# Own rows of a graph attention layer: summed on ScalarE and VectorE instead of TensorE

### What is the reference?

```python
# x: 8192 x 128; adj: 8192 x 8192, 0/1, about 8 ones in a row
h = relu(layernorm(x));  x = x + L0(h, adj)       # first layer: cosine attention
h = relu(layernorm(x));  x = x + L1(h, adj)       # second layer, where the change is

def L1(node_features, adjacency_matrix, W, b_W, a_vec, b_a):
    h = node_features @ W.T + b_W
    a1, a2 = a_vec[:128], a_vec[128:]
    e = (h @ a1)[:, None] + (h @ a2)[None, :] + b_a[0]
    e = where(e > 0, e, 0.2 * e)
    scores = where(adjacency_matrix > 0, e, -9e15)
    return softmax(scores, axis=1) @ h
```

### Which lines change?

ScalarE multiplies each gathered own row by its weight into `diag`, which now holds scaled rows in a ring of three. VectorE adds the five, scales the sum and adds it to the residual. The sum of weights comes from the exponential's accumulator. TensorE multiplies the chunks alone, 128 columns instead of 130. The ring of chunks has 33 places instead of 28, and GpSimd waits for the last reader of the place that it fills, instead of for the tile seven back.

```diff
--- before.py
+++ after.py
@@ -75,7 +75,7 @@
     SLOTS = K + MOST
     PAIRED = [(end - first) for first, end in SPAN]
     AT1, MASKS1 = 8, 10
-    GR1, CR1 = 7, 28
+    GR1, CR1 = 7, 33
     RN, ONE = D, D + 1
     ROW = D + 2
     CODE, ID, OFF, REC = D, D + S, D + S + 1, D + S + 2
@@ -437,8 +437,9 @@
         rest = [h2[:, p, :] for p in range(2)]
         ends = cand[:, :, :, :].rearrange("p a r s -> p (a r s)")[:, 0:T].rearrange("p (q u) -> p q u", u=QT)
         assert pos[0] - g_at <= (GR * K + CR) * ROW + CR * REC
-        negm, share = sb("negm", [P, 2]), sb("share", [P, 2])
+        negm, share, total = sb("negm", [P, 2]), sb("share", [P, 2]), sb("total", [P, 4])
         T_ps, WT_ps, out_ps = (ps[0], ps[1], ps[6], ps[7]), ps[2:4], ps[4:6]
+        own_sum = Wc[:, 1, :]
         on_diag = [prod[p][:, 0:MOST, :] for p in range(2)]
         mean_ps = ps[5]
 
@@ -490,6 +491,10 @@
 
             return 16 * sum(len(GIVEN[v % QT]) for v in range(t % GR, t + 1, GR))
 
+        def last_reader(g):
+
+            return max(v for v in range(T) if g - C * (v // QT) in range(*SPAN[v % QT]))
+
         def window(t):
 
             (first, n), g = span(t), GIVEN[t % QT]
@@ -531,13 +536,15 @@
             second.all_stored(pool)
             for t in range(T):
                 (h, u), q = divmod(t, QT), t % GR1
-                if t >= GR1:
-                    pool.wait_ge(s_pv1, t - GR1 + 1)
+                if C * h + GIVEN[u][-1] >= CR1:
+                    pool.wait_ge(s_pv1, last_reader(C * h + GIVEN[u][-1] - CR1) + 1)
                 for c in GIVEN[u]:
                     pool.indirect_dma_start(
                         out=GS[:, (C * h + c) % CR1, :], out_offset=None, in_=tab1,
                         in_offset=bass.IndirectOffsetOnAxis(ap=idx_shared[:, h, c:c + 1], axis=0),
                         bounds_check=None).then_inc(s_gs[u], 16)
+                if t >= GR1:
+                    pool.wait_ge(s_dg1, t - GR1 + 1)
                 for s in range(K):
                     pool.indirect_dma_start(
                         out=GO[q][:, s, :], out_offset=None, in_=tab1,
@@ -569,15 +576,13 @@
                 last.then_inc(s_tr1, 1)
 
             def weighted(t):
-                p, q, h, (first, n) = t % 2, t % GR1, t // QT, span(t)
-                pe.wait_ge(s_dg1, t + 1)
+                p, h, (first, n) = t % 2, t // QT, span(t)
                 pe.wait_ge(s_WT, 2 * t + 2)
                 if t >= 2:
                     pe.wait_ge(s_rows1, t - 1)
-                for s in range(K + n):
-                    lhs = diag[p][:, s, :] if s < K else WT[p][:, s - K, :]
-                    rhs = GO[q][:, s, :] if s < K else GS[:, (C * h + first + s - K) % CR1, :]
-                    last = nc.tensor.matmul(out_ps[p][:, 0:ROW], lhs, rhs, start=s == 0, stop=s == K + n - 1)
+                for c in range(n):
+                    last = nc.tensor.matmul(out_ps[p][:, 0:D], WT[p][:, c, :], GS[:, (C * h + first + c) % CR1, 0:D],
+                                            start=c == 0, stop=c == n - 1)
                 last.then_inc(s_pv1, 1)
 
             edge_scores(0)
@@ -604,13 +609,13 @@
             def own_weights(t):
                 p, (first, n) = t % 2, span(t)
                 act.wait_ge(s_sc, t + 1)
+                if t >= DR:
+                    act.wait_ge(s_rows1, t - DR + 1)
                 nc.scalar.activation(sc[p][:, 0:K + n * P], sc[p][:, 0:K + n * P], ACT.Exp,
-                                     bias=negm[:, p:p + 1]).then_inc(s_ex1, 1)
+                                     bias=negm[:, p:p + 1], accum_out=total[:, t % 4:t % 4 + 1]).then_inc(s_ex1, 1)
                 act.wait_ge(s_ex1, t + 1)
-                if t >= 2:
-                    act.wait_ge(s_pv1, t - 1)
                 for s in range(K):
-                    last = nc.scalar.activation(diag[p][:, s, :], ident[:, :], ACT.Copy, scale=sc[p][:, s:s + 1])
+                    last = nc.scalar.activation(diag[t % DR][:, s, :], GO[t % GR1][:, s, 0:D], ACT.Copy, scale=sc[p][:, s:s + 1])
                 last.then_inc(s_dg1, 1)
 
             for t in range(AT1):
@@ -638,11 +643,15 @@
                 link(nc.vector.scalar_tensor_tensor(out=rest[p], in0=meanb[:, :], scalar=none_all[:, t:t + 1],
                                                     in1=res[:, t, :], op0=ALU.mult, op1=ALU.add))
                 link.add(nc.vector.tensor_tensor(rest[p], rest[p], bias[:, :], ALU.add))
-                dve.wait_ge(s_pv1, t + 1)
+                dve.wait_ge(s_dg1, t + 1)
                 d = share[:, p:p + 1]
-                link(nc.vector.tensor_scalar(d, out_ps[p][:, ONE:ONE + 1], none_all[:, t:t + 1], None, ALU.add))
+                link.add(nc.vector.tensor_reduce(own_sum[:, :], diag[t % DR][:, :, :].rearrange("p s c -> p c s"), AX.X, ALU.add))
+                link(nc.vector.tensor_scalar(d, total[:, t % 4:t % 4 + 1], none_all[:, t:t + 1], None, ALU.add))
                 link(nc.vector.reciprocal(d, d))
                 link(nc.vector.tensor_tensor(d, d, some_all[:, t:t + 1], ALU.mult))
+                link(nc.vector.scalar_tensor_tensor(out=rest[p], in0=own_sum[:, :], scalar=d, in1=rest[p],
+                                                    op0=ALU.mult, op1=ALU.add))
+                dve.wait_ge(s_pv1, t + 1)
                 if t >= 4:
                     dve.wait_ge(s_out[t % 4], 16 * (t // 4))
                 nc.vector.scalar_tensor_tensor(out=outb[t % 4], in0=out_ps[p][:, 0:D], scalar=d, in1=rest[p],
```

### What did one profiled run look like?

The page is one execution under the profiler, slowest core; times in us unless marked ns, Lnnn a source line. Parts: engine busy times, 40 slices in busy tenths (PEclk is TensorE's granted clock), DMA queues, the critical chain, the costliest instruction groups (busy, mean ns, idle before and its releaser), DMA issues.

```text
span 1596.2 us, 21638 instructions
## 1 busy us (share of the span) xinstructions
PE 1065.1 (67%) x5729; PEld 807.2 (51%) x5729; DVE 1048.8 (66%) x4249; ACT 964.9 (60%) x2795; POOL 1096.1 (69%) x1121
## 2 busy tenths in 40 slices
PE   6977778778778777787867256555445545556556
PEld 4654556555555555555556155454444444445455
DVE  6995788878887888878786245445445445545445
ACT  5663877787777868877778554454444454444433
POOL 2246776777767767666764577777777777777774
PEclk9997998899998999989887577777887788777778
DMA  9999999999999999999922222222222222222222
GB/s 364 420 386 393 392 398 402 395 367 397 401 367 387 400 402 373 401 400 402 400 69 48 47 57 57 59 58 58 59 59 58 57 58 60 56 58 59 57 59 44
DMA packets 90471, 358.41 MB, mean 225 GB/s; under 512 B 23653, under 2 KB 36328, under 8 KB 57576
## 3 DMA queue, kind: packets, MB, share of 16 engines
q1 hardware_dynamic: 49128, 277.05, 43.6%
q0 software_dynamic: 34304, 71.42, 17.3%
q10 hardware_dynamic: 6912, 8.52, 1.5%
HBM read 344.18 MB, written 12.72 MB: 224 GB/s over the span
## 4 chain that ended last, share of the span: by engine, by line
POOL 49%; issue 19%; DMA 15%; PE 8%; DVE 6%; ACT 3%; SPq 0%; POOLq 0%; ACTq 0%; DVEq 0%
POOL arena L542 19%; POOL arena L537 13%; DMA arena<-in_adj_dram 11%; POOL arena L965 10%; POOL arena L973 7%; DMA arena<-tab,idx_shared 4%; PE ps L1027 2%; PE ps L580 1%; ACT prod L1215 1%; PE ps L1062 1%; PE ps L1050 1%; DMA tab<-arena 1%; PE ps L1008 1%; PE ps L1064 1%; DVE norm L1379 1%
## 5 line engine op out<-in xcount | busy, mean ns | idle before, releaser
L965 POOL DMA_INDIRECT arena<-tab,idx_own x320 | 322.5, 1008 | 119.7 <-issue 94.5
L542 POOL DMA_INDIRECT arena<-tab,idx_own x320 | 327.0, 1022 | 97.5 <-issue 97.5
L1027 PE MATMUL ps<-arena,fold 128*128 128x512 fp8e4 x1024 | 282.4, 413 | 87.2 <-DMA arena<-in_adj_dram 87.1
L557 PE MATMUL ps<-prod,column 128*128 128x384 f32 (+1 forms) x128 | 106.8, 935 | 315.8 <-DVE prod L633 315.8
L607 ACT ACTIVATE arena<-arena,negm 128x773 f32<-128x773 f32 (+1 forms) x64 | 58.5, 914 | 378.0 <-DVE negm L679 378.0
L973 POOL DMA_INDIRECT arena<-tab,idx_shared x216 | 204.0, 945 | 104.4 <-issue 55.3
L633 DVE TENSOR_TENSOR prod<-ident,arena 128x384 f32<-128x384 f32 (+3 forms) x70 | 39.6, 573 | 345.7 <-DMA arena<-tab,idx_shared 345.7
L537 POOL DMA_INDIRECT arena<-tab,idx_shared x216 | 203.9, 944 | 86.6 <-issue 64.6
L1027 PEld LDWEIGHTS ps<-arena,fold 128*128 128x128 bf16 x1024 | 92.6, 100 | 232.1 <-DMA arena<-in_adj_dram 122.6
L1215 ACT ACTIVATE prod<-prod,arena 128x128 f32<-128x128 f32 x528 | 203.4, 390 | 0.0
L557 PEld LDWEIGHTS ps<-prod,column 128*128 128x128 f32 x128 | 29.3, 285 | 330.8 <-issue 303.0
(11 more groups left out here) (200 smaller groups left out, 2423.7 us busy)
## 6 DMA issues: line engine op xcount, KB each, us to landing
arena<-in_adj_dram SPq DMA_DIRECT2D x256, 1024.0 KB, 16.2
arena<-tab,idx_own POOLq DMA_INDIRECT x640, 2.7
arena<-tab,idx_shared POOLq DMA_INDIRECT x432, 2.6
tab<-arena ACTq DMA_DIRECT2D x16, 260.0 KB, 7.4
tab<-tw ACTq DMA_DIRECT2D x32, 130.0 KB
res<-in_x_dram SPq DMA_DIRECT2D x8, 512.0 KB, 11.6
out_dram<-arena SPq DMA_DIRECT2D x64, 64.0 KB, 1.6
prod<-in_L_gnn_Wq_dram SPq DMA_DIRECT2D x1, 64.0 KB
```

The costliest lines, as they stand in the source:

```text
L542: pool.indirect_dma_start(out=GO[q][:, s, :], out_offset=None, in_=tab1, in_offset=bass.IndirectOffsetOnAxis(ap=idx_own[:, t, s:s + 1], ax ...
L557: last = nc.tensor.matmul(T_ps[t % 4][:, 0:n * P], column[:, 0:1].to_broadcast([P, P]), on_diag[t % 2][:, 0:n, :], start=True, stop=True)
L965: pool.indirect_dma_start(out=G[t % GR][:, s, :], out_offset=None, in_=tab0, in_offset=bass.IndirectOffsetOnAxis(ap=idx_own[:, t, s:s + 1] ...
L1027: last = nc.tensor.matmul(keys_ps[t % 2], fold[:, PIECE_BITS * f + b, :], ring8[m % RING][:, b * WORDS:(b + 1) * WORDS], start=False, stop ...
```

### How long did it take before?

| what | value |
|---|---|
| time, median of 3 runs | 1599.94 us (1598.86 to 1613.44) |
| the profiled execution | 1598.24 us, span 1596.2 us |
| busy: PE, DVE, ACT, POOL | 1065.1, 1048.8, 964.9, 1096.1 us |
| 1000 to 1200 us, busy: PE, DVE, ACT, POOL | 106.05, 97.56, 88.59, 152.76 us |
| own gathers of the second layer (L542) | 320, mean 1022 ns |
| chunk gathers of the second layer (L537) | 216, mean 944 ns |
| diagonals (L613, ACT) | 320, mean 389 ns |
| granted TensorE clock, 1000 to 1200 us | 0.79 |

### What was predicted before the run?

The prediction took GpSimd, issuing the second layer's gathers one after the other, as the bound. It summed 1599.9 - 1 (ring) - 1 (end) + 3 (collision) = 1601 us, range 1594 to 1611.

### Did it help?

Change in run time: +0.51%.

The changed kernel took 1608.03 us against 1599.94 us, medians of 31 executions each: ratio 1.0051, with a 95% interval of 1.0042 to 1.0059. It is 8.1 us slower.

What follows compares the result with a forecast made beforehand.

Steps and rivals of the forecast that it cites:

- The ring: Larger ring of chunks in the second layer: frees buffers that GpSimd waited 0.9 us for, 1 us less at most.
- the collision: Gathers starting near the end of VectorE's added reduction and two-input operation: 0.05 us a tile, 3 us more over 64 tiles.
- the end: After the gathers: own matmuls of two tiles leave the chain, 2.2 us less; longer VectorE work, 1.2 more; net -1 us.
- GpSimd sets the pace: Second layer: GpSimd issues gathers one after the other, never waiting for data, about 10.4 of 10.8 us a tile.
- the saved matmuls: Five of eleven matmuls, some 2 us a tile, are taken from TensorE, an engine that waits.
- The way to a faster kernel that it named: Shifted VectorE phase spares GpSimd a stall of at most 0.56 us a tile: about 1575 us; over 1% faster given 0.03.

### Why was the prediction right, and which of its terms were not?

**The main cause.** The change makes the kernel 8.1 us slower (ratio 1.0051) by two costs of VectorE's new work. One new operation, a scaled add with two inputs in SBUF, stalls a gather of GpSimd by 0.10 us in 48 of the 64 tiles, 4.8 us, and what stands behind the last gather grew from 15.2 to 18.2 us, 3.0 us. Together that is 7.8 us. Shifting the operation by 0.2 us took 3.6 us away, leaving the new work out of the last four tiles took 4.2 us away, and both together brought the kernel to 0.9991 of the time before (0.9980 to 1.0001). The prediction was 1601 us, range 1594 to 1611, within 1% at 0.91. It held because GpSimd was rightly named as the limit and because the range was wide, not because the terms were right. The ring was put 1 us too low, the collision 1.8 and the end 4.0, all on the same side, 6.8 of the 7 us between 1601 and 1608.

**GpSimd sets the pace, and the saved matmuls are worth nothing: right.** The prediction said that the second layer is a row of gathers, 0.94 us and a gap of 0.30 us each, and that TensorE waits. With five useless matmuls put back into each tile the kernel took 1610.72 us against 1610.56 us of the changed kernel. Between 1000 and 1200 us TensorE's busy time fell with the change from 106.05 to 92.77 us, and its mean granted clock from 0.79 to 0.64 of full speed (a mix of its two levels, 2.4 and 1.2 GHz). The useless matmuls raised the clock to 0.74 without any gain. TensorE was busy for 53% of this stretch before the change, and that was no sign of a limit.

**A larger ring, 1 us less: wrong by that 1 us.** With 28 places instead of 33 the changed kernel took 1610.6 us, as with 33. The waits for TensorE that the trace names are the gap of 0.3 us under another name, 0.9 us for three of them before the change.

**The collision, forecast at 0.05 us a tile and 3 us in all: the mechanism was right, the size was 4.8 us.** The prediction had two operations near a gather's start, the reduction and the scaled add, and charged little for each. The reduction reads one tile and does not collide: a gather that began inside it, 0.68 us behind its start, took 0.94 us. The scaled add reads two tiles in SBUF. It began 0.12 us ahead of a gather and ended 0.23 us behind that gather's start, and the gather took 1.04 us. The reduction mattered in another way. It was estimated at 0.8 us from an operation of 773 elements that takes 0.96, and took 1.26. With 0.8 us the add, from 1208.45 to 1208.80 us in one tile, would have ended 0.23 us ahead of the gather at 1208.57; by this reckoning the 0.46 us more put it onto that start, in 48 tiles. A small extra operation of 0.16 us put it behind the gather's start. Chunk gathers over 1 us fell from 49 to 4, and the time from 1610.56 to 1606.96 us.

The Trainium skill says this under "SBUF — State Buffer", section "Who interferes with whom": an operation of VectorE with two inputs in SBUF contends with a GpSimd instruction that reads SBUF, one with a single input does not unless it runs in a mode that uses both pairs of ports, and the order of issue decides who is blocked. The traces agree on the inputs: the stall is 0.10 us with 0.23 us left of the add, 0.56 with 0.70 left of the longer two-input operation over 773 elements, and 0 where the operation was the reduction. On the order they show more. With the gather 0.07 us first, neither was held: the gather took 0.94 us and the add 0.35. And a gather that begins just behind such an operation is not held either. Over the eight traces 430 gathers began at most 0.04 us into a two-input operation with over 0.17 us left of it, and one was held; 708 began 0.05 us or more into one, and all but seven, all of one trace, were held. Why the first hundredths of a microsecond are free stays open.

**The end, forecast at 1 us less: this is the step that failed.** It came out 3.0 us longer. The prediction took the own matmuls of two tiles off a chain through TensorE, 2.2 us (its own row, 1.36 us a tile, gives 2.7), and charged the new VectorE work once, 1.2 us. But behind the last scores the finishing work of three tiles stands in a row on VectorE, and that of a fourth stands between the last gather and these scores. Finishing a tile grew from 1.49 us (1581.31 to 1582.80 in the trace before) to 3.04 us. For the four: 4 x 1.55 = 6.2 us more, against 3.0 us in which VectorE waited for TensorE before. The difference is 3.2 us, measured 3.0. With the new work left out of the last four tiles the end was 14.35 us, and VectorE waited 2.40 us for TensorE again. So the end belongs to VectorE in the changed kernel and to TensorE without the new work, where its length hangs on the clock: with both edits the last matmuls took 1.60 us at a granted clock of 1.00 instead of 2.93 at 0.50, and the end was 13.09 us.

**The sum.** 1599.9 + 0 (ring) + 4.8 (collision) + 3.0 (end) = 1607.7 us, measured 1608.03. The forecast was 1601. The sum closes on the measured time, but its terms are from single traces, whose spans differ by 9.8 us.

**The way to a faster kernel that it named, about 1575 us, did not come.** A shift of VectorE's phase was to spare GpSimd the stall at the longer two-input operation. (0.56 us in each of 64 tiles would be 36 us; its 1575 fits the own gathers' mean, 0.08 us over 0.94 for 320 of them, 26 us.) But 54 own gathers took over 1.2 us, 56 before. VectorE starts a tile on a gather's landing, and the operation follows at the same distance in both kernels, 1.91 us behind that start in the last tile of each. A second hold shows in the rows: the small operation ahead of it, 0.23 us by itself, took up to 0.48 us and ended with the running gather in 28 tiles before the change and in 30 after. It was held wherever it began 0.48 to 0.65 us behind the gather's start, and nowhere where it began 0.45 us or less behind it. In these tiles the long operation begins right behind the end of a gather, and the next gather finds 0.70 us of it left, whatever VectorE did before.

**What stays open.** The two spans of the profiles differ by 9.8 us, and 2.45 us of that lie ahead of the second layer. The first gather came anywhere between 888.5 and 892.6 us in seven traces of kernels that are alike up to there, and at 887.1 in the one trace of the kernel before. With both costs taken away about 0.6 us and at most 2.2 us were left for a third, so a small part of the difference may be real; more traces of the kernel before would be needed. The stretch of the gathers, too, was 698.3 us in one trace of the changed kernel and 700.5 in another, by longer stalls of own gathers (1027 ns in the mean instead of 1020). All later traces have 1026 or 1027, and the one trace of the kernel before has 1022, close to the first of the changed kernel, so this looks like the occasion and not the change; that is not shown, since the kernel before was traced once. Why the reduction takes 1.26 us for 640 elements, when the other takes 0.96 for 773, was not tried. It reads with a step and sums five at a time, where the other reads in order into one number; that this is the reason is a guess.

### What carries over to other kernels?

Where GpSimd issues gathers without a pause, ask of every operation added to VectorE two things: whether it reads two tiles in SBUF, and where its start lies against the next gather's. Both can be read from one timeline, and here 0.16 us of idle work in the right place was worth 3.6 us. Read the start of both: the changed kernel has two operations of 0.35 us with two inputs ahead of each tile's last one, and only the one that began 0.12 us ahead of a gather cost anything, not the one that began 0.02 us ahead. And count work that follows a loop once per tile that still stands there when the limiting engine stops: moving it off one engine that waits onto another can make that one the end.

### What did the runs show of the hardware?

More work made the kernel faster: an extra VectorE operation of 0.16 us in each of 64 tiles took 3.6 us off the time. A gather that begins 0.05 us or more into a VectorE operation with two SBUF inputs is held for what is left of it less about 0.13 us (0.56 us with 0.70 left, 0.10 with 0.23 left). One that begins 0.07 us ahead of the operation is not held at all, and neither is one that begins up to 0.04 us behind its start (one in 430). The hold also goes the other way: an operation of 128x5 elements that took 0.23 us alone took 0.47 us and ended with the running gather. Raising the mean granted TensorE clock of the changed kernel from 0.64 to 0.74 by useless matmuls moved the time by 0.2 us; at the very end of the program, where TensorE was the last, twelve matmuls took 1.60 us at a granted clock of 1.00 and 2.93 at 0.50.
